# One block for two normalisations ahead of the grouped attention, in a five-layer kernel on one core

### Which function is being tuned?

```python
def _layernorm(x, axis=-1, eps=1e-05):
    m = jnp.mean(x, axis=axis, keepdims=True)
    v = jnp.var(x, axis=axis, keepdims=True)
    return (x - m) / jnp.sqrt(v + eps)
...
    def _L1_ffn_ref(x, ln1_w, ln2_w, wq, wk, wv, wo, router_w, w1, w2, w3):
        ...
        EPS_RMS = 1e-06
        ...
        def _rmsnorm(v, w):
            return v * jax.lax.rsqrt(jnp.mean(v * v, axis=-1, keepdims=True) + EPS_RMS) * w
        h = _rmsnorm(x, ln1_w)
        q = (h @ wq.T).reshape(Bx, Tx, NH, HD).transpose(0, 2, 1, 3)
        k = (h @ wk.T).reshape(Bx, Tx, NKV, HD).transpose(0, 2, 1, 3)
        v = (h @ wv.T).reshape(Bx, Tx, NKV, HD).transpose(0, 2, 1, 3)
        ...
        x = x + y @ wo.T
...
    h = h + _L1_ffn_ref(_layernorm(h, axis=-1), L1_ffn_ln1_w, ...)
```

### What was edited?

A new function, `normalise_twice`, takes the place of the two calls of `normalise`. It makes the first normalisation as before; the second's sum of squares isn't summed anew but is the first's, multiplied twice on 128 x 32 numbers by the first's reciprocal root. The second's output is the first's times the second's reciprocal root, with no channel weights in it. The weights go, one for each partition, into a tile `channel`, and the attention multiplies the rows of `w_qkv` by it ahead of the scaling by 0.25; the projection waits for both. The half-by-half order on DVE changes, one fill on POOL (`K_four`) moves into the one block, and the block's weights come by two DMAs of 64 numbers.

```diff
--- before.py
+++ after.py
@@ -164,6 +164,87 @@
     return kept, 5 if biased else 3
 
 
+def normalise_twice(nc, tag, x, centred, scaled, weight_row, weight, beside):
+
+    HT = NT // 2
+    with ExitStack() as ctx:
+        m = Scope(nc, ctx, tag)
+        sq = m.sb("sq", [P, NT, C])
+        mean, ssq, std, std2 = (m.sb(n, [P, NT]) for n in ("mean", "ssq", "std", "std2"))
+        eps = m.sb("eps", [P, 2])
+        ready, loaded, step, squared, rooted = (m.sem(n) for n in ("ready", "loaded", "step", "squared", "rooted"))
+        block = m.block()
+        names = ["sum0", "sum1", "mean0", "mean1", "cen0", "cen1", "ssq0", "rstd0", "once0", "twice0", "ssq1", "out0",
+                 "rstd1", "once1", "twice1", "out1", "again0", "scaled0", "again1", "scaled1"]
+        at = {n: k + 1 for k, n in enumerate(names)}
+        of = lambda v, h: v[:, h * HT:(h + 1) * HT]
+        along = lambda v: v.unsqueeze(2).broadcast_to([P, HT, C])
+
+        @block.sync
+        def _(sp):
+            for r in range(2):
+                sp.dma_start(weight[r * C:(r + 1) * C, :], weight_row.rearrange("o c -> c o")).then_inc(loaded, 16)
+            sp.wait_ge(loaded, 32)
+
+        @block.vector
+        def _(dve):
+            tt = nc.vector.tensor_tensor
+
+            def spread(h):
+                dve.wait_ge(squared, h + 1)
+                nc.vector.tensor_reduce(of(ssq, h), of(sq, h), AX.X, ALU.add).then_inc(step, 1)
+
+            def invert(h):
+                dve.wait_ge(rooted, h + 1)
+                nc.vector.reciprocal(of(std, h), of(std, h)).then_inc(step, 1)
+                dve.wait_ge(step, at[f"rstd{h}"])
+                tt(of(ssq, h), of(ssq, h), of(std, h), ALU.mult).then_inc(step, 1)
+                dve.wait_ge(step, at[f"once{h}"])
+                tt(of(ssq, h), of(ssq, h), of(std, h), ALU.mult).then_inc(step, 1)
+
+            for h in range(2):
+                nc.vector.tensor_reduce(of(mean, h), of(x, h), AX.X, ALU.add).then_inc(step, 1)
+            for h in range(2):
+                dve.wait_ge(step, at[f"sum{h}"])
+                nc.vector.tensor_scalar(of(mean, h), of(mean, h), 1.0 / C, None, ALU.mult).then_inc(step, 1)
+            for h in range(2):
+                dve.wait_ge(step, at[f"mean{h}"])
+                tt(of(centred, h), of(x, h), along(of(mean, h)), ALU.subtract).then_inc(step, 1)
+            spread(0)
+            invert(0)
+            spread(1)
+            tt(of(centred, 0), of(centred, 0), along(of(std, 0)), ALU.mult).then_inc(step, 1)
+            invert(1)
+            tt(of(centred, 1), of(centred, 1), along(of(std, 1)), ALU.mult).then_inc(step, 1)
+            for h in range(2):
+                dve.wait_ge(rooted, 3 + h)
+                nc.vector.reciprocal(of(std2, h), of(std2, h)).then_inc(step, 1)
+                dve.wait_ge(step, at[f"again{h}"])
+                tt(of(scaled, h), of(centred, h), along(of(std2, h)), ALU.mult).then_inc(step, 1)
+            dve.wait_ge(step, at["scaled1"])
+
+        @block.scalar
+        def _(act):
+            for h in range(2):
+                act.wait_ge(step, at[f"cen{h}"])
+                nc.scalar.activation(of(sq, h), of(centred, h), ACT.Square).then_inc(squared, 1)
+            act.wait_ge(ready, 2)
+            for h in range(2):
+                act.wait_ge(step, at[f"ssq{h}"])
+                nc.scalar.activation(of(std, h), of(ssq, h), ACT.Sqrt, bias=eps[:, 0:1], scale=1.0 / C).then_inc(rooted, 1)
+            for h in range(2):
+                act.wait_ge(step, at[f"twice{h}"])
+                nc.scalar.activation(of(std2, h), of(ssq, h), ACT.Sqrt, bias=eps[:, 1:2], scale=1.0 / C).then_inc(rooted, 1)
+
+        @block.gpsimd
+        def _(pool):
+            nc.gpsimd.memset(eps[:, 0:1], EPS).then_inc(ready, 1)
+            nc.gpsimd.memset(eps[:, 1:2], EPS_RMS).then_inc(ready, 1)
+            beside(pool)
+
 def normalise(nc, tag, x, out, rms=False, weight_row=None, bias_row=None, one=False, beside=None):
 
 
@@ -680,7 +761,7 @@
             need(dve, h_done, 2 * N)
 
 
-def grouped_attention(nc, tag, xs, xn, ident, ident_bf, wqkv, rope, w_out, V_all, q_n, k_n, K_four, mask):
+def grouped_attention(nc, tag, xs, xn, ident, ident_bf, channel, wqkv, rope, w_out, V_all, q_n, k_n, K_four, mask):
 
 
 
@@ -890,7 +971,7 @@
             def project(b):
 
                 out = [bank("p", b, r) for r in range(2)]
-                need(pe, w_scaled, 1)
+                need(pe, w_scaled, 2)
                 taken_by_now(pe, "x", b)
                 for j in range(T // 2):
                     for r in range(2):
@@ -1174,6 +1255,8 @@
                         by_position(b, r)
 
             dve.wait_ge(loaded, 64)
+            nc.vector.tensor_scalar(w_qkv[:], w_qkv[:], channel[:, 0:1], None, ALU.mult).then_inc(w_scaled, 1)
+            need(dve, w_scaled, 1)
             nc.vector.tensor_scalar(w_qkv[:, 0:C], w_qkv[:, 0:C], 0.25, None, ALU.mult).then_inc(w_scaled, 1)
             for n in range(FIRST, FIRST + 3):
                 place_heads(n)
@@ -2564,6 +2647,7 @@
                 K_four = m.sb("K_four", [P, 2, T, 4, P], BF16)
                 mask = m.sb("mask", [P, 4, P], BF16)
                 xn = m.sb("xn", [P, NT, C])
+                channel = m.sb("channel", [P, 1])
                 w_ready = m.sem("w_ready")
 
                 def begin(pool):
@@ -2577,16 +2661,11 @@
                                             pattern=[[0, 4], [-1, P]], channel_multiplier=1).then_inc(w_ready, 1)
                     nc.gpsimd.memset(k_n[:, :, :, 0:1], 1.0).then_inc(w_ready, 1)
                     nc.gpsimd.memset(V_all[:, :, :, 0:1], 1.0).then_inc(w_ready, 1)
-                    pool.wait_ge(w_ready, 7)
-
-                def clear_keys(pool):
-
                     nc.gpsimd.memset(K_four[:], 0.0).then_inc(w_ready, 1)
                     pool.wait_ge(w_ready, 8)
 
-                normalise(nc, "n1", hid, xs, beside=begin)
-                normalise(nc, "q1v", xs, xn, rms=True, weight_row=ins["ln1"], beside=clear_keys)
-                grouped_attention(nc, "q1", xs, xn, ident, ident_bf, ins["wqkv"], ins["rope"], ins["woT"], V_all, q_n, k_n,
+                normalise_twice(nc, "n1", hid, xs, xn, ins["ln1"], channel, begin)
+                grouped_attention(nc, "q1", xs, xn, ident, ident_bf, channel, ins["wqkv"], ins["rope"], ins["woT"], V_all, q_n, k_n,
                                   K_four, mask[:].rearrange("p h k -> p (h k)"))
         if "moe1" in stages:
             moe_layer("m1", ("rms", "silu"), xs, ins["router1"], ins["ln2"],
```

### What did one profiled run look like?

One profiled execution on the slowest core, in us unless ns is written; L12 is line 12 of the kernel. 1 busy time (PEld: TensorE's weight loads), 2 busy tenths in 40 slices (PEclk: granted clock), 3 DMA queues, 4 the chain that ended last, 5 costly groups with the idle time before them and its releaser, 6 DMA issues. The chain is left out here.

```text
span 2931.6 us, 37603 instructions
## 1 busy us (share of the span) xinstructions
PE 2458.3 (84%) x13710; PEld 960.6 (33%) x13710; DVE 2188.4 (75%) x3369; ACT 1337.6 (46%) x2239; POOL 668.8 (23%) x732
## 2 busy tenths in 40 slices
PE   3334999999999999999999659499378999659997
PEld 2221333333333333333333323222133333423332
DVE  6586999999999999999766444657576664357776
ACT  1122555555555555555655424445234554423332
POOL 3474434334333333330000110100222221100000
PEclk9655999999999999999999769699689999579998
DMA  4132111111111111110000000000000000000001
GB/s 137 56 102 62 58 44 53 50 44 58 45 48 51 48 51 51 44 50 10 1 1 1 1 5 1 1 1 1 3 1 2 2 1 2 1 18 1 1 1 30
DMA packets 50423, 83.51 MB, mean 28 GB/s; under 512 B 23160, under 2 KB 33400, under 8 KB 50240
## 3 DMA queue, kind: packets, MB, share of 16 engines
q0 software_dynamic: 24576, 67.14, 7.8%
q1 hardware_dynamic: 25664, 13.96, 1.8%
HBM read 78.24 MB, written 2.10 MB: 27 GB/s over the span
## 5 line engine op out<-in xcount | busy, mean ns | idle before, releaser
L1773 ACT ACTIVATE l0a_ex<-l0a_p_s 128x512 f32<-128x512 f32 x1024 | 555.9, 595 | 586.6 <-PE l0a_p_s L1636 583.1
L1934 DVE TENSOR_REDUCE l0a_down<-l0a_p_m 128x1 f32<-128x1024 f32 x512 | 625.2, 1221 | 121.6 <-PE l0a_p_m L1619 112.0
L1559 POOL DMA_INDIRECT tk_pixels<-pixels,tk_I_all x480 | 479.8, 1000 | 729.0 <-DVE tkd_half L1844 597.7
L1648 PE MATMUL l0a_p_z<-l0a_ex,l0a_V_two 128*64 128x512 f32 x2048 | 555.6, 621 | 0.2 <-ACT l0a_ex L1773 0.2
L1636 PE MATMUL l0a_p_s<-l0a_q_full,l0a_K_two 64*128 64x512 f32 x2048 | 528.9, 595 | 11.8 <-ACT l0a_ex L1773 11.8
L1101 DVE TENSOR_REDUCE q1a_part<-q1a_p_r 128x4 f32<-128x512 f32 x288 | 180.5, 686 | 89.2 <-PE q1a_p_r L933 70.1
L1619 PE MATMUL l0a_p_m<-l0a_K_bf,l0a_q_bf 64*128 64x512 bf16 x1024 | 202.9, 393 | 25.8 <-DVE l0a_down L1934 25.8
L1636 PEld LDWEIGHTS l0a_p_s<-l0a_q_full,l0a_K_two 64*128 64x128 f32 x2048 | 198.5, 191 | 37.7 <-ACT l0a_ex L1773 24.1
L1041 ACT ACTIVATE q1a_ex<-q1a_p_s 128x1024 f32<-128x1024 f32 (+1 forms) x192 | 145.5, 808 | 135.1 <-PE q1a_p_s L980 134.3
L2329 PE MATMUL m1e_p_a<-m_X_all,m1e_w_in 64*128 64x512 f32 x352 | 181.4, 629 | 17.9 <-DVE m1e_spread L2430 17.2
L1619 PEld LDWEIGHTS l0a_p_m<-l0a_K_bf,l0a_q_bf 64*128 64x128 bf16 x1024 | 49.5, 93 | 439.4 <-issue 242.3
(11 more groups left out here) (393 smaller groups left out, 3442.8 us busy)
## 6 DMA issues: line engine op xcount, KB each, us to landing
tks_patch<-patches SPq DMA_DIRECT2D x8, 1024.0 KB, 6.7
tk_pixels<-pixels,tk_I_all POOLq DMA_INDIRECT x512
l0a_q_full<-l0a_shift SPq DMA_DIRECT2D x128, 4.0 KB
out_tokens<-g_hid SPq DMA_DIRECT2D x1, 2048.0 KB, 11.1
m1e_w_in<-w SPq DMA_DIRECT2D x2, 340.0 KB
q1a_Q_all<-q1a_shift SPq DMA_DIRECT2D x32, 4.0 KB
m1e_w<-w SPq DMA_DIRECT2D x1, 320.0 KB
l1a_q_full<-l1a_shift SPq DMA_DIRECT2D x16, 4.0 KB
```

Of the source, the lines that this page charges most:

```text
L1559: nc.gpsimd.indirect_dma_start(out=patch[r][:, n, :], out_offset=None, in_=d["pixels"], in_offset=bass.IndirectOffsetOnAxis(ap=I_all[:, ta ...
L1648: nc.tensor.matmul(p_z[e * C:(e + 1) * C, :], V_two[:, b % 2, t, :], ex[:, (2 * u + e) % RE, :], start=(t == 0), stop=(t == T - 1)).then_i ...
L1773: nc.scalar.activation(ex[:, c % RE], p_s[c % 3][:], ACT.Exp).then_inc(exp_done, 1)
L1934: reduce(down[i % 2][:, t:t + 1], p_m[:], AX.X, ALU.max, negate=True).then_inc(m_taken, 1)
```

### What were the times without the change?

| | |
|---|---|
| time, median of 3 runs | 2932.62 us (2929.66 to 2933.18) |
| the profiled execution's own time | 2933.38 us |
| its span in the trace | 2931.6 us |
| busy PE, DVE, ACT, POOL over the span | 2458.3, 2188.4, 1337.6, 668.8 us |
| 2080 to 2118 us (the two normalising blocks): busy PE, DVE, ACT, POOL | 0.34, 33.04, 10.10, 15.27 us |
| 2118 to 2135 us: busy PE, DVE, ACT, POOL | 6.83, 4.24, 5.02, 3.24 us |
| granted TensorE clock, 2118 to 2135 us / 2135 to 2160 us / 2160 to 2200 us | 0.50 / 0.82 / 1.00 |
| granted TensorE clock, 2200 to 2400 us / 2400 to 2560 us / 2560 to 2932 us | 0.96 / 0.79 / 0.92 |

### Did it help?

The edit hardly moved the run time (-0.29%).

| | before | after |
|---|---|---|
| median | 2932.59 us (11 runs, 2929.06 to 2937.08) | 2923.99 us (11 runs, 2921.62 to 2926.31) |
| ratio after / before | | 0.9971, 95% interval 0.9964 to 0.9979 |
| span of the profiled execution | 2931.6 us | 2919.9 us |
| first normalising sum to the attention's first DMA | 2080.44 to 2117.62: 37.18 us | 2079.53 to 2107.64: 28.11 us |

The kernel became 8.6 us faster, 0.29%. The profiled executions stand 11.7 us apart, more than the medians, so the total isn't read from them; the stretch that the change touches is.

What follows compares the result with a forecast made beforehand. DVE's chain was taken to bound the stretch before the attention, with PE idle: 2108.3 us against 2117.6 us, 9.3 us saved, about 0.35 us given back for w_qkv's pass, net 9.0 us: 2923.6 us, between 2918 and 2929 us.

Steps and rivals of the forecast that it cites:

- Each microsecond off DVE's chain there comes off the time: Between the normalising blocks' start and the attention: PE idle, DVE sets the end, so its savings there shorten the time.
- What is removed: Before the attention: one change of blocks, second squares, second sum of squares (4.47 us), pass with the weights (4.43 us).
- The lost overlap: In the first half's normalising: DVE waits from 2092.46 us for the root (2093.87 us), summing the second half after 2094.8 us.
- The small operations: In the merged block on DVE: reciprocal 0.41 us, two small multiplications 0.25 us each, second inversion 0.9 us.
- The change of blocks: From DVE's last multiplication in the block to the attention's first DMA: 0.77 us.
- Inside the attention, 0.35 us more ahead of the projection: Ahead of the attention's projection: one more pass over w_qkv, about 0.35 us with its wait.
- The fill of `K_four`: On POOL in the merged block: takes 6.92 us and fits beside DVE's chain.
- The way to the other side: In attention and experts, started 9 us earlier, TensorE's clock falls sooner or longer: 15 us at lower level, 2938.5 us.

Runs made afterwards that it cites:

- the kernel with the weights alone: The kernel before with the channel weights moved into w_qkv and their pass gone, both blocks and second sums kept: 2926.82 us, ratio 0.9986.

### Why was the prediction right?

The time was forecast at 2923.6 us, 2918 to 2929 us, with a chance of 0.77 for faster by over 0.2%, and came out at 2923.99 us, 0.29% faster. The saving in the stretch was right in its mechanism; that the number came within 0.4 us is in part luck, as two terms missed by 0.4 us in opposite directions (below) and the runs of one kernel alone spread over 4.7 to 8.0 us. The main cause is that the chain of DVE between the second attention and the grouped attention got 9.07 us shorter, 28.11 us from first sum to the attention's first DMA against 37.18 us, while PE waits and what ACT and POOL do ends ahead of DVE; when two passes whose result nobody reads, 8.88 us together, were put on that chain and all else was left as changed, the time went back to 2932.34 us, before's 2932.04 us.

- Each microsecond off DVE's chain there comes off the time: right, as closely as the times can tell. With both sums of squares together the stretch was 26.3 us and the time 2920.1 us; with the weights put back as a pass 32.3 and 2926.7 us; with the weights' pass alone taken away 32.9 and 2926.8 us; with two unread passes added 37.0 and 2932.3 us. The time of the kernel before in those rounds, 2932.04 us, less what the stretch lost, plus 0.32 us where `w_qkv` has its pass, gives 2921.5, 2927.2, 2928.1 and 2932.2 us: the medians lie within 1.3 us of that.
- What is removed: right. The weights' pass of 4.43 us took 4.28 us with it when it alone was moved into `w_qkv`; the rest, with the pass kept, saved 4.85 us. Between the first block's last multiplication (2099.76 us) and the second's first reciprocal (2107.23 us) lay 7.47 us of change of blocks, second squares and second sums, which are gone. Of these 2.50 us were given back: the first normalisation ended 9.54 us after the start of its sum of squares, and now the reciprocal of the second root begins 12.04 us after it, about 1.8 us more for the new wait and 0.7 us more for the four small multiplications. That leaves 4.97 us, and the other steps lost 0.12 us of it.
- The lost overlap: right in kind and nearly in size. DVE was to wait from the first half's sum to the root, 1.4 us; it waited 1.73 us, since the root ended 3.97 us after the first sum's start, not 3.65 us. ACT's table load no longer ran ahead of the sum's end but began 0.34 us after ACT was free and 0.09 us after the sum ended. Why it now waits for the sum was not tried and stays open; the code differs in that ACT's wait for the constants now stands just ahead of its wait for the sum. With both sums put ahead of the inversion the stretch shrank by 1.83 us, to 26.28 us.
- The small operations: over-sized, and by luck that balanced the wait. The two multiplications on 128 x 32 numbers were estimated at 0.25 us each and took 0.19 us, the reciprocal 0.35 us and not 0.41 us; an inversion took 0.72 us and not 0.9 us. The end of the chain was forecast 17.3 us after the start of the first sum of squares, and came 17.30 us after it (2089.35 to 2106.65 us), by terms that missed by 0.4 us each way (the first reciprocal started 4.01 us after that sum did, not 3.65 us; the two inversions were 0.2 us shorter each).
- The change of blocks: mis-sized, 0.99 us and not 0.77 us. The 0.77 us was read from a block whose last DVE instruction nobody waits for. The kernel before already showed the other size, between its two blocks: the first ends with such a wait, and the second began 0.99 us after it (2099.76 to 2100.75 us). With two unread passes added and waited for it was 0.98 us, with the weights' pass put back and not waited for 0.77 us. That is the main part by which the saving came to 9.07 us and not 9.3 us.
- Inside the attention, 0.35 us more ahead of the projection: the pass takes 0.32 us; in the two traces compared, the projection starts 0.23 us later after the first DMA, as DVE's wait for the weights was 0.09 us shorter. The fill of `K_four` (6.97 us) off the path: right, it ended at 2094.43 us, 12.2 us ahead of DVE.
- The way to the other side, an earlier fall of TensorE's clock later on that would end the run at 2938.5 us: it didn't come. The 15 us that it reckoned with came from no measurement (and 2923.6 and 15 are 2938.6). The stretch that had shown 0.79 (2400 to 2560 us) shows 0.80 (2390 to 2550 us), the experts' stretch shows 0.93 before and after, and from the attention's last addition to the experts' it was 400.9 and 400.0 us.

9.07 less 0.32 us is 8.75 us by the trace, 8.84 us with the 0.23 us, and the medians say 8.6 us.

### What carries over to other kernels?

Between two stages that PE fills there can be a stretch in which one engine sets the pace; it shows as a row of blocks with PE idle. Here what was taken from or put on DVE's chain there came off or onto the time, within 1.3 us in five comparisons, though the stretch was 1.3% of the span. When two normalisations with no per-channel factor between them are merged, the second's statistic follows from the first's on a few small numbers, and a per-channel factor behind them belongs in the weights of the next product, at 0.3 us here against 4.4 us for a pass over the data. Keep independent work between a statistic and its root: an inversion moved ahead of the second half's sum cost 1.8 us of the 10.9 us that were to be had in the stretch.

### What did the hardware show that was not expected?

The mean granted clock of whole executions lay near one of two values, 0.902 to 0.905 or 0.933 to 0.938, in each of the six kernels, and the time doesn't get shorter with the higher one. Of the changed kernel's 11 runs the four at about 0.905 took 2921.6 to 2926.1 us and the seven at about 0.936 took 2923.7 to 2926.3 us. Of the 25 later runs of the kernel before, the fourteen at the lower value had a median of 2931.2 us and the eleven at the higher one 2933.5 us, in ranges that overlap. In the six profiles the difference lies in the first 400 us. The windows there, first of the changed kernel, then of the kernel with the weights alone:

```profile
0.00:400.00 400.00, 210.83 (x1174) 110.06 (x1176) 303.16 (x446) 114.53 (x218) 184.95 (x188) 0.77 0.27 79
```

```profile
0.00:400.00 400.00, 210.57 (x1174) 110.09 (x1176) 303.35 (x446) 114.57 (x218) 184.32 (x188) 1.00 0.27 79
```

A granted clock of 0.77 against 1.00, and PE's busy time is the same, 210.83 and 210.57 us. So a difference in this number alone doesn't show a slower engine; here the busy times have to be compared with it. What it stands for in this stretch stays open.
